# Selective scan: three of sixteen input products move from VectorE to GpSimd, and their decays to PSUM

## The edit

For the states 4, 9 and 14 of each unit, the row of B is no longer spread by TensorE into PSUM but by a DMA into a new SBUF buffer (Bs, one buffer), from a DRAM copy that now holds the rows of B and of C. GpSimd multiplies it by du and writes the product into the slot dA[k % 3]; it does so right after the output product of state k - 3. ScalarE writes the decay of these states into psB[k % 2], once the scan of state k - 2 is done. VectorE scans with the two operands' homes exchanged and makes no product for these states.

```diff
--- before.py
+++ after.py
@@ -1291,14 +1291,28 @@
     s_ex, s_sp, s_dl, s_du = sem("sp_exp"), sem("sp_log"), sem("delta_ready"), sem("du_ready")
     s_B, s_da, s_bx, s_sc = sem("b_spread"), sem("decay_ready"), sem("input_ready"), sem("scanned")
     s_D, s_hc, s_y, s_yc = sem("d_term"), sem("hc_ready"), sem("y_added"), sem("y_copied")
-    s_sz, s_g, s_cst = sem("z_silu"), sem("gated"), sem("c_stored")
+    s_sz, s_g, s_cst = sem("z_silu"), sem("gated"), sem("rows_stored")
+    s_bp = sem("input_by_pool")
     STEPS = NB * 2
     UNITS = STEPS * CI
     K = UNITS * NS
     DAR, HSR, HCR, CR = 3, 3, 3, 4
     s_cl = [sem(f"c_loaded{k}") for k in range(CR)]
     LAG = DAR
-
+    BY_POOL, BR = (4, 9, 14), 1
+    s_bl = [sem(f"b_loaded{k}") for k in range(BR)]
+
+    def by_pool(k):
+
+        return k % NS in BY_POOL
+
+    def pool_count(k):
+
+        return sum(by_pool(i) for i in range(k + 1))
+
+    def dve_count(k):
+
+        return k + 1 - pool_count(k)
 
     plan = [("conv", 0, c, h) for c in range(CI) for h in range(2)] + [("xp", 0, 0, h) for h in range(2)]
     plan += [("dt", 0, 0, h) for h in range(2)] + [("z", 0, 0, h) for h in range(2)]
@@ -1330,6 +1344,7 @@
         hs = [sb(f"hs{k}", [P, S]) for k in range(HSR)]
         hc = [sb(f"hc{k}", [P, S]) for k in range(HCR)]
         Cs = [sb(f"Cs{k}", [P, S]) for k in range(CR)]
+        Bs = [sb(f"Bs{k}", [P, S]) for k in range(BR)]
         psB = [pb(f"psB{k}", [P, S]) for k in range(2)]
         psS = [pb(f"psS{k}", [P, BANK]) for k in range(2)]
         psY = pb("psY", [P, S])
@@ -1453,7 +1468,7 @@
             spread_B(0)
             spread_B(1)
             for k in range(K):
-                if k + 2 < K:
+                if k + 2 < K and not by_pool(k + 2):
                     spread_B(k + 2)
                 if k:
                     add_y(k - 1)
@@ -1565,9 +1580,12 @@
                 c = m % CI
                 if n == 0:
                     act.wait_ge(s_dl, m + 1)
-                if k >= DAR:
+                if by_pool(k):
+                    act.wait_ge(s_sc, k - 1)
+                elif k >= DAR:
                     act.wait_ge(s_sc, k - DAR + 1)
-                act.activation(dA[k % DAR][:, :], delta[c][:, :], ACT.Exp, scale=negA[:, c, n:n + 1]).then_inc(s_da, 1)
+                home = psB[k % 2] if by_pool(k) else dA[k % DAR]
+                act.activation(home[:, :], delta[c][:, :], ACT.Exp, scale=negA[:, c, n:n + 1]).then_inc(s_da, 1)
 
             def copy_y(m):
                 st, c = divmod(m, CI)
@@ -1636,16 +1654,22 @@
                     dve.wait_ge(s_dl, m + 1)
                     dve.wait_ge(s_u, st + 1)
                     if k:
-                        dve.wait_ge(s_bx, k)
+                        dve.wait_ge(s_bx, dve_count(k - 1))
+                        dve.wait_ge(s_bp, pool_count(k - 1))
                     dve.tensor_tensor(du[:, :], delta[c][:, :], u[st % 2][:, c, :], ALU.mult).then_inc(s_du, 1)
                     dve.wait_ge(s_du, m + 1)
-                dve.wait_ge(s_B, k + 1)
-                dve.tensor_tensor(psB[k % 2][:, :], psB[k % 2][:, :], du[:, :], ALU.mult).then_inc(s_bx, 1)
-                dve.wait_ge(s_bx, k + 1)
+                if by_pool(k):
+                    dve.wait_ge(s_bp, pool_count(k))
+                    decay, fed = psB[k % 2], dA[k % DAR]
+                else:
+                    dve.wait_ge(s_B, dve_count(k))
+                    dve.tensor_tensor(psB[k % 2][:, :], psB[k % 2][:, :], du[:, :], ALU.mult).then_inc(s_bx, 1)
+                    dve.wait_ge(s_bx, dve_count(k))
+                    decay, fed = dA[k % DAR], psB[k % 2]
                 dve.wait_ge(s_da, k + 1)
                 if k >= HSR:
                     dve.wait_ge(s_hc, k - HSR + 1)
-                dve.tensor_tensor_scan(hs[k % HSR][:, way], dA[k % DAR][:, way], psB[k % 2][:, way], 0.0,
+                dve.tensor_tensor_scan(hs[k % HSR][:, way], decay[:, way], fed[:, way], 0.0,
                                        ALU.mult, ALU.add).then_inc(s_sc, 1)
                 prepare(k)
 
@@ -1663,6 +1687,14 @@
                 pool.wait_ge(s_yc, m + 1)
                 pool.wait_ge(s_sz, CI * b + c + 1)
                 pool.tensor_tensor(home, home, sz[:, c, :], ALU.mult).then_inc(s_g, 1)
+
+            def feed(k):
+
+
+                i = pool_count(k) - 1
+                pool.wait_ge(s_bl[i % BR], 16 * (i // BR + 1))
+                pool.wait_ge(s_du, k // NS + 1)
+                pool.tensor_tensor(dA[k % DAR][:, :], Bs[i % BR][:, :], du[:, :], ALU.mult).then_inc(s_bp, 1)
 
             add_delta(0)
             for k in range(K):
@@ -1672,6 +1704,8 @@
                 if k >= HCR:
                     pool.wait_ge(s_y, k - HCR + 1)
                 pool.tensor_tensor(hc[k % HCR][:, :], hs[k % HSR][:, :], Cs[k % CR][:, :], ALU.mult).then_inc(s_hc, 1)
+                if k + DAR < K and by_pool(k + DAR):
+                    feed(k + DAR)
                 if n == 4 and m:
                     gate(m - 1)
                 if n == (5 if m % CI == 0 else 8) and m + 1 < UNITS:
@@ -1685,13 +1719,20 @@
                 st, c = divmod(m, CI)
                 if n == 0 and c == 0:
                     sp.wait_ge(s_hi, 2 * (st + 1))
-                    sp.dma_start(net.cd[st % 2, :, :], bcx[NS:2 * NS, :]).then_inc(s_cst, 16)
+                    sp.dma_start(net.cd[st % 2, :, :], bcx[0:2 * NS, :]).then_inc(s_cst, 16)
                     sp.wait_ge(s_cst, 16 * (st + 1))
                 if k >= CR:
                     sp.wait_ge(s_hc, k - CR + 1)
-                sp.dma_start(Cs[k % CR][:, :], net.cd[st % 2, n:n + 1, :].to_broadcast([P, S])).then_inc(s_cl[k % CR], 16)
+                if by_pool(k):
+                    i = pool_count(k) - 1
+                    if i >= BR:
+                        sp.wait_ge(s_bp, i - BR + 1)
+                    sp.dma_start(Bs[i % BR][:, :], net.cd[st % 2, n:n + 1, :].to_broadcast([P, S])).then_inc(s_bl[i % BR], 16)
+                sp.dma_start(Cs[k % CR][:, :], net.cd[st % 2, NS + n:NS + n + 1, :].to_broadcast([P, S])).then_inc(s_cl[k % CR], 16)
             for k in range(CR):
                 sp.wait_ge(s_cl[k], 16 * (K // CR))
+            for k in range(BR):
+                sp.wait_ge(s_bl[k], 16 * (pool_count(K - 1) // BR))
 
 
 def mamba_out(nc, net, pre):
@@ -1858,7 +1899,7 @@
                     phase(mamba_norm, "mn_")
 
                     net.G0 = mid.enter_context(nc.sbuf_tensor("G0", [P, NB, CI, S], F32))
-                    net.cd = nc.dram_tensor("c_rows", (2, NS, S), F32, kind="Internal").ap()
+                    net.cd = nc.dram_tensor("c_rows", (2, 2 * NS, S), F32, kind="Internal").ap()
                     net.MT = mid.enter_context(nc.sbuf_tensor("MT", [P, 2, CI, D], F32))
 
                     def gated(b, d):
```

## What the kernel has to compute

```python
h = exp(delta[:, :, None] * A) * h + (delta * u)[:, :, None] * B[:, None, :]   # one time step
y = einsum('bdn,bn->bd', h, C) + u * D
```

## Baseline

| | |
|---|---|
| time, median of 3 runs | 3011.65 us (3006.23 to 3015.38) |
| profiled execution: own time, span | 3011.97 us, 3010.1 us |
| TensorE matmul busy | 2321.7 us (77%) |
| VectorE busy | 2414.0 us (80%) |
| ScalarE busy | 1563.8 us (52%) |
| GpSimd busy | 1312.4 us (44%) |
| bytes moved by DMA | 324.22 MB, mean 108 GB/s |

### Profiler output for the unedited kernel

The page is one execution under the profiler, slowest core; times in us unless marked ns, Lnnn a source line. Parts: engine busy times, 40 slices in busy tenths (PEclk is TensorE's granted clock), DMA queues, the critical chain, the costliest instruction groups (busy, mean ns, idle before and its releaser), DMA issues. The chain is left out here.

```text
span 3010.1 us, 38435 instructions
## 1 busy us (share of the span) xinstructions
PE 2321.7 (77%) x12410; PEld 1090.4 (36%) x12410; DVE 2414.0 (80%) x5448; ACT 1563.8 (52%) x2292; POOL 1312.4 (44%) x980
## 2 busy tenths in 40 slices
PE   3688888853995488887987988775688888844995
PEld 1123333242884233333333333232123323243884
DVE  7689999553876589999999999948699999453875
ACT  3167676711663256556656656423177767712663
POOL 3223232154443167777777777743211111154443
PEclk8589999956998689999999999997599999956997
DMA  2323332003774044444443444410100000004774
GB/s 61 101 79 127 107 112 107 32 30 133 228 233 155 8 140 142 146 148 142 146 149 141 146 149 146 147 56 28 65 19 23 22 27 19 2 31 142 233 235 154
DMA packets 120069, 324.22 MB, mean 108 GB/s; under 512 B 32768, under 2 KB 42176, under 8 KB 112960
## 3 DMA queue, kind: packets, MB, share of 16 engines
q1 hardware_dynamic: 108864, 298.84, 29.4%
q0 software_dynamic: 9984, 20.99, 1.9%
q10 hardware_dynamic: 1024, 1.97, 0.2%
HBM read 259.08 MB, written 62.65 MB: 107 GB/s over the span
## 5 line engine op out<-in xcount | busy, mean ns | idle before, releaser
L1674 POOL TENSOR_TENSOR ms_hc<-ms_hs,ms_Cs 128x1024 f32<-128x1024 f32 x256 | 622.2, 2435 | 239.7 <-DVE ms_hs L1648 210.5
L1648 DVE TENSOR_TENSOR_SCAN ms_hs<-ms_dA,ms_psB 128x1024 f32<-128x1024 f32 x256 | 585.4, 2287 | 9.9 <-ACT ms_dA L1570 1.0
L1409 PE MATMUL ms_psY<-ms_hc,identf 128*128 128x512 f32 x1024 | 484.4, 595 | 4.1 <-POOL ms_hc L1674 3.5
L1570 ACT ACTIVATE ms_dA<-ms_delta,ms_negA 128x1024 f32<-128x1024 f32 x256 | 292.3, 1145 | 260.7 <-DVE ms_hs L1648 260.3
L617 ACT ACTIVATE f0c_probs<-f0c_ps 128x512 f32<-128x512 f32 x576 | 311.1, 599 | 174.3 <-PE f0c_ps L528 171.2
L617 ACT ACTIVATE f1c_probs<-f1c_ps 128x512 f32<-128x512 f32 x576 | 311.0, 599 | 159.9 <-PE f1c_ps L528 156.8
L1643 DVE TENSOR_TENSOR ms_psB<-ms_psB,ms_du 128x1024 f32<-128x1024 f32 x256 | 310.1, 1211 | 1.2
L1399 PE MATMUL ms_psB<-ms_bc,sel 96*128 96x512 bf16 x512 | 155.8, 386 | 147.0 <-DVE ms_hs L1648 145.9
L435 POOL TENSOR_SCALAR_AFFINE_SELECT f1c_probs<-f1c_probs 128x512 f32<-128x512 f32 x128 | 79.2, 637 | 405.4 <-ACT f1c_probs L617 405.4
L1409 PEld LDWEIGHTS ms_psY<-ms_hc,identf 128*128 128x128 f32 x1024 | 194.4, 190 | 169.0 <-issue 125.0
L435 POOL TENSOR_SCALAR_AFFINE_SELECT f0c_probs<-f0c_probs 128x512 f32<-128x512 f32 x128 | 79.2, 637 | 362.5 <-ACT f0c_probs L617 362.5
(11 more groups left out here) (414 smaller groups left out, 4367.0 us busy)
## 6 DMA issues: line engine op xcount, KB each, us to landing
ms_Cs<-c_rows SPq DMA_DIRECT2D x256, 512.0 KB, 3.6
f_experts<-expert_parts SPq DMA_DIRECT2D x46, 1536.0 KB, 7.3
token_rows<-f0c_zero SPq DMA_DIRECT2D x64, 272.0 KB, 2.4
expert_parts<-f0c_parts SPq DMA_DIRECT2D x8, 1536.0 KB, 6.9
f0m_xt<-token_rows SPq DMA_DIRECT2D x23, 272.0 KB
f1m_xt<-token_rows SPq DMA_DIRECT2D x23, 272.0 KB, 2.8
f_QS<-q_parts SPq DMA_DIRECT2D x128, 48.0 KB
f_QS<-q_parts SPq DMA_DIRECT2D x192, 32.0 KB
```

The costliest lines, as they stand in the source:

```text
L1409: ins = pe.matmul(psY[:, hf], net.identf[:, :], hc[k % HCR][:, hf], start=(n == 0), stop=(n == NS - 1), skip_group_check=True)
L1570: act.activation(dA[k % DAR][:, :], delta[c][:, :], ACT.Exp, scale=negA[:, c, n:n + 1]).then_inc(s_da, 1)
L1648: dve.tensor_tensor_scan(hs[k % HSR][:, way], dA[k % DAR][:, way], psB[k % 2][:, way], 0.0, ALU.mult, ALU.add).then_inc(s_sc, 1)
L1674: pool.tensor_tensor(hc[k % HCR][:, :], hs[k % HSR][:, :], Cs[k % CR][:, :], ALU.mult).then_inc(s_hc, 1)
```

## Measured

The kernel now needs 0.96% less time.

The changed kernel takes 2984.02 us, median of 4 runs (2977.31 to 2987.17), against 3009.62 us for the kernel before (4 runs, 3006.23 to 3015.38): a ratio of 0.9904, 95% interval 0.9886 to 0.9922. It is 25.6 us faster; 2968 us were forecast, with a range of 2954 to 2998 us. Its profiled execution took 2987.17 us, with a span of 2985.4 us.

What follows compares the result with a forecast made beforehand. VectorE was taken to bound the scan phase, busy 913 of 930 us. Removing 48 products saves 58 us, waits give back 14, net 44 us: 2968 us predicted, range 2954 to 2998 us.

Steps and rivals of the forecast that it cites:

- VectorE sets the pace of the scan, and 48 products less is the gain: Scan phase: VectorE busy 913 of 930 us; removing 48 products of 1.21 us saves 58 us, all on the path.
- Scans and exponentials unchanged with exchanged homes: VectorE's scans stay at 2.29 us; ScalarE's exponentials are as many, their deadline one scan tighter, covered by idle time.
- GpSimd has room on average but not everywhere: Scan phase: 48 added products, 113 us, make GpSimd busy about 804 of 880 us; states 4 to 9 crowd.
- Waits give back some 14 us: First half of each of 8 steps: state 9's input 1 to 2 us late, then a row about 0.5 us late.
- The late row of B: GpSimd's added products: row lands 3.6 us after request, against 2.36 us of work; about a microsecond's wait when behind.
- The slower outcome: All 19 GpSimd products of a unit stretched to 3.35 us: 68 us per unit, kernel near 3175 us; slower: chance 0.08.

Runs made afterwards that it cites:

- second comparison: The changed kernel run once more, unaltered, against the kernel before: 2984.38 us against 3010.72 us, ratio 0.9923.

## Afterwards

### Why the prediction was right about the direction and too high about the gain

**VectorE sets the pace of the scan, and 48 products less is the gain: right.** The forecast had 58 us, the timeline shows 59.6. With GpSimd's new products left out and all else of the change in place, the scan phase fell from 927.7 to 870.1 us and the kernel took 2958.9 us. This is the main cause of the measured outcome: VectorE's removed products, 59.6 us, less 24.6 us that the phase gives back.

**Scans and exponentials unchanged with exchanged homes: right,** 2.27 against 2.29 us and 1.12 against 1.14 us; VectorE waited for a decay once in the phase, 1.0 us, as before.

**GpSimd has room on average but not everywhere: right.** It was busy 796 of 893 us; the forecast said 804 of 880.

**Waits give back some 14 us: the term that failed.** The forecast looked for them only where VectorE wants an input from GpSimd or a row from TensorE: 1 to 2 us at state 9 in the first unit of each step, and 0.5 us for a late row behind it. They came at that place in 7 of the 8 steps, with 0.6 to 0.85 us for the input and 0.3 to 0.7 us for the row; over the whole phase these two kinds of wait came to 5.6 and 3.8 us. The largest part, 12.6 us, was elsewhere, where the forecast had nothing: at the du product at the head of each unit, which took 1.20 us before and 1.99 us in the mean after. The timeline of VectorE in the kernel before, at such a head (start, duration):

```profile
1297.93 1.20 DVE L1640 TENSOR_TENSOR ms_du<-ms_delta,ms_u 128x1024 f32<-128x1024 f32 x1
```

and of GpSimd at the same place:

```profile
1298.15 3.20 POOL L1674 TENSOR_TENSOR ms_hc<-ms_hs,ms_Cs 128x1024 f32<-128x1024 f32 x1 [1.09 <-DVE ms_hs L1648]
```

GpSimd had finished its earlier work, came second, and its product of usually 2.36 us took 3.20: the 0.84 us fell on an engine with time to spare. In the changed kernel, VectorE:

```profile
1292.85 2.32 DVE L1659 TENSOR_TENSOR ms_du<-ms_delta,ms_u 128x1024 f32<-128x1024 f32 x1
```

GpSimd, with the wait for the row of B of state 14 and the four products that pile up behind it:

```profile
1284.82 2.35 POOL L1697 TENSOR_TENSOR ms_dA<-ms_Bs,ms_du 128x1024 f32<-128x1024 f32 x1 [1.98 <-DMA ms_Bs<-c_rows]
1287.13 10.26 POOL L1706 TENSOR_TENSOR ms_hc<-ms_hs,ms_Cs 128x1024 f32<-128x1024 f32 x4
```

Now GpSimd is in the middle of a product when du comes, and VectorE takes 1.12 us longer, on the path. GpSimd pays there too: its four products took 10.26 us, where four at the same place took 9.30 us in a run in which du read one operand from PSUM. In that run all 16 du products took 1.20 to 1.22 us beside the same work on GpSimd, and GpSimd's output products 605.3 us instead of 619.9. DMA traffic is not the cause: with all the new loads and none of GpSimd's new products, at 182 GB/s, du took 1.20 us. The Trainium skill, SBUF — State Buffer, section Who interferes with whom, states it as a rule: a VectorE instruction with two SBUF inputs and a GpSimd instruction that reads SBUF exclude each other, and the one that starts later is blocked. The traces here agree, with 1.20 us for du where it starts first and up to 2.34 us where GpSimd does.

**The late row of B was seen, and what follows from it was not.** The forecast had GpSimd waiting about a microsecond for the row of B when it is behind. It waited 1.2 us in the mean, 24.5 us in 20 places (34.3 us in 32 places in a second profile of the changed kernel). What this wait does to the du product some 8 us later, in the rows above, was left out. The row is asked for only when the output product four states back is done, and takes 3.6 us to land. With the same rows asked for two states earlier, and the same products of 113 us on GpSimd, the wait was gone, du was back at 1.20 us, the waits for GpSimd and TensorE fell to 3.4 and 2.6 us, the scan phase took 875.9 us and the kernel 2956.3 us. So the late row is what cost the phase 16.8 of its 24.6 us, 12.6 of them through the collision at du. Of the 7.8 us that the phase still gives back with the early row, 6.0 are VectorE's waits for GpSimd and TensorE. Changing du alone, so that it reads one operand from PSUM, left the kernel at 2982.2 us and the phase 1.3 us shorter, but that change brought 7.7 us of waits of its own, since du then had to wait for a row from TensorE that it does not need otherwise. What the collision costs by itself is therefore shown only together with the early row.

**The rest of the gap.** The phase gave 35.0 us (33.6 in the second profile) and the medians 25.6 (26.3 in the second comparison). Some 7 to 9 us are missing outside the phase, in code that the change does not touch. The profiled executions spent there 2082.4 us before, 2092.7 and 2081.7 us in the two of the changed kernel, 2095.6 with du from PSUM, 2084.1 without GpSimd's products, and 2078.6 with the earlier row. TensorE's busy time outside the phase goes with them: 1546.1, 1557.4, 1548.7, 1564.3, 1549.0 and 1542.6 us in the same order, for 10,452 to 10,459 matmuls, while VectorE's stays between 1500.1 and 1501.4 us. So the time outside moves with how fast TensorE's matmuls run, which fits a granted clock that varies between executions; no run isolates it. One kernel varies that way by itself: of seven runs of the kernel before, the fastest took 3002.68 us at a mean granted clock of 0.894 and the slowest 3018.35 us at 0.887. The eight runs of the changed kernel have 0.873 to 0.880 over the whole execution. Part of that is its lower clock inside the phase (0.96 against 0.99); why both medians fell on the same side outside it stays open.

**The slower outcome did not come.** The forecast gave a slower kernel, near 3175 us, a chance in case all of GpSimd's products stretched to 3.35 us; their median stayed at 2.36 us.

### What to carry to other kernels

When work is moved to an engine with idle time, follow that engine to the end of the unit and look at every instruction of the pacing engine that can collide with it, those that are not part of the change too: the 12.6 us here fell on 16 products that nobody had touched. For each new product, ask when its operand is requested and not only when it is needed; a load requested behind one buffer's release 2.4 us ahead of its use and landing after 3.6 us cost 17 us, and asking two states earlier gave it back with no extra buffer. Where a run that removes a cost brings nothing, first count the waits that its own edit has added; here they were 7.7 us, more than half of the 12.6 us that the run was to show. And a collision can be the last link of a chain, so look also for what made the engines meet.

### What the runs showed of the hardware

VectorE pays for the exclusion only where GpSimd started first; GpSimd was stretched in either order. In the kernel with the earlier row GpSimd starts second and is stretched, VectorE is not; VectorE's timeline first:

```profile
1284.03 1.20 DVE L1659 TENSOR_TENSOR ms_du<-ms_delta,ms_u 128x1024 f32<-128x1024 f32 x1
```

and GpSimd's:

```profile
1284.24 3.19 POOL L1706 TENSOR_TENSOR ms_hc<-ms_hs,ms_Cs 128x1024 f32<-128x1024 f32 x1 [0.69 <-DVE ms_hs L1672]
```

A VectorE product or scan with one operand in PSUM was not slowed by a busy GpSimd: 252.1 us for 208 products (1.21 us each) in a phase with GpSimd busy for 89% of the time, and a scan of 2.29 us at most in either arrangement. The DMA traffic of the phase rose from 143 to 178 GB/s; the median landing of the rows of C went from 3.6 to 4.2 us, without a wait of GpSimd for them. With the earlier row it was 3.8 us at 181 GB/s, so the traffic alone does not set it.

TensorE's granted clock fell in short stretches of the changed kernel's scan phase. In the kernel before it was 1.00 in every stretch from 1080 to 1920 us. At the head of the unit shown above, in the changed kernel (two stretches with the clock third from the end, then TensorE):

```profile
1266.00:1286.00 20.00, 15.53 (x39) 5.76 (x37) 19.83 (x12) 13.40 (x13) 17.71 (x9) 1.00 0.56 177
1286.00:1294.00 8.00, 5.08 (x9) 1.98 (x10) 7.82 (x5) 3.33 (x3) 8.00 (x4) 0.60 0.42 162
...
1287.11 0.61 PE L1414 MATMUL ms_psB<-ms_bc,sel 96*128 96x512 bf16 x2 [2.23 <-DVE ms_hs L1672]
1289.53 3.78 PE L1424 MATMUL ms_psY<-ms_hc,identf 128*128 128x512 f32 x4 [1.81 <-POOL ms_hc L1706]
...
1296.35 1.88 PE L1424 MATMUL ms_psY<-ms_hc,identf 128*128 128x512 f32 x4
```

TensorE had stood idle for 2.23 us, waiting for a scan, and then for 1.81 us, waiting for GpSimd's product. The 0.60 is a mean over 8 us; from 1290 to 1294 us the granted clock was 0.50, the lower of its two levels, 1.2 GHz. On the path this cost little, since VectorE waited 3.8 us for TensorE in the whole phase. The late row is not its only cause: without GpSimd's products, and with the earlier row, the phase still had 0.97.
